# Attention products in four phases of 32-row contractions, with token products between them

**Profile.** How to read it: one execution, slowest core, us unless ns; L and a number is a source line. 1 busy time by engine, 2 the same in 40 slices (tenths; PEclk the granted TensorE clock), 3 DMA queues, 4 the chain that set the end, 5 groups by cost and what they waited for, 6 DMA issues and landing times. The chain is left out here.

```text
span 3268.5 us, 76735 instructions
## 1 busy us (share of the span) xinstructions
PE 3152.3 (96%) x29568; PEld 1983.7 (61%) x29568; DVE 1991.5 (61%) x3378; ACT 1261.5 (39%) x2043; POOL 1062.1 (32%) x1878
## 2 busy tenths in 40 slices
PE   4999999999999999999999999999999858999998
PEld 4666666666666666666666666666666544555554
DVE  4465565555565655655565656556555596777776
ACT  2434344443434344443434343444434262222221
POOL 1122222222122222222222222222221235776776
PEclk8999999999999999999999999999999979999999
DMA  4213131222223131212222131213222105247222
GB/s 160 80 70 110 67 105 67 105 77 95 95 77 114 67 105 67 105 71 101 80 92 102 70 115 67 105 67 105 72 100 81 59 33 200 57 151 263 70 62 67
DMA packets 148617, 306.81 MB, mean 94 GB/s; under 512 B 37628, under 2 KB 38396, under 8 KB 146144
## 3 DMA queue, kind: packets, MB, share of 16 engines
q1 hardware_dynamic: 109152, 253.68, 22.2%
q0 software_dynamic: 39424, 52.57, 5.1%
HBM read 213.45 MB, written 178.96 MB: 120 GB/s over the span
## 5 line engine op out<-in xcount | busy, mean ns | idle before, releaser
L412 PE MATMUL turn_ps<-wT_hi,qkv_hi_sb 128*128 128x384 f16 x1536 | 502.5, 327 | 3.5 <-DVE wT_lo L726 1.2
L413 PE MATMUL turn_ps<-wT_lo,qkv_hi_sb 128*128 128x384 f16 x1536 | 502.0, 327 | 0.0
L414 PE MATMUL turn_ps<-wT_hi,qkv_lo_sb 128*128 128x384 f16 x1536 | 501.5, 327 | 0.0
L412 PE MATMUL wide_ps<-tok_hi_sb,x_hi 128*128 128x512 f32 x864 | 356.2, 412 | 10.3 <-DVE x_lo L707 10.3
L707 DVE TENSOR_TENSOR x_lo<-x_raw_sb,x_hi 128x768 fp32r<-128x768 f32 x144 | 139.8, 972 | 343.2 <-ACT x_hi L589 343.2
L414 PE MATMUL wide_ps<-tok_hi_sb,x_lo 128*128 128x512 f32 x864 | 341.7, 395 | 0.0
L413 PE MATMUL wide_ps<-tok_lo_sb,x_hi 128*128 128x512 f32 x864 | 341.6, 395 | 0.0
L610 ACT ACTIVATE kT_sb<-turn_ps,qkv_b_sb,down_sb 64x384 f32<-64x384 f32 x384 | 256.4, 668 | 110.7 <-PE turn_ps L414 106.8
L921 POOL TENSOR_TENSOR kept<-coef,xf_sb 128x3 f32<-128x3 f32 x48 | 9.2, 192 | 849.6 <-DVE xf_sb L762 849.6
L1330 PE MATMUL prod<-w_hi_sb,xT_hi 128*128 128x512 f16 x704 | 267.4, 380 | 0.2 <-DVE xT_lo L1282 0.2
L1331 PE MATMUL prod<-w_lo_sb,xT_hi 128*128 128x512 f16 x704 | 267.3, 380 | 0.0
(11 more groups left out here) (218 smaller groups left out, 6204.4 us busy)
## 6 DMA issues: line engine op xcount, KB each, us to landing
x_raw_sb<-in_patches SPq DMA_DIRECT2D x144, 384.0 KB, 5.3
token_rows<-xf_sb SPq DMA_DIRECT2D x48, 774.0 KB, 5.9
token_rows<-resid_sb SPq DMA_DIRECT2D x48, 768.0 KB, 3.6
out_rows<-resid_sb SPq DMA_DIRECT2D x48, 768.0 KB, 4.1
shift_scratch<-bd SPq DMA_DIRECT2D x48, 384.0 KB, 2.4
bd<-shift_scratch SPq DMA_DIRECT2D x192, 96.0 KB, 2.2
piece<-in_expert_pieces SPq DMA_DIRECT2D x48, 341.5 KB, 3.2
w_raw_sb<-in_expert_wT SPq DMA_DIRECT2D x16, 1024.0 KB, 6.2
```

The lines of the kernel that those rows point to most:

```text
L412: pe.matmul(out, a_hi, b_hi, start=first, stop=False)
L413: pe.matmul(out, a_hi, b_lo, start=False, stop=False)
L414: return pe.matmul(out, a_lo, b_hi, start=False, stop=last)
```

**Timings so far.**

| what | before |
|---|---|
| median of 3 runs | 3270.84 us (3269.67 to 3272.19) |
| the profiled execution's own time | 3270.31 us |
| its span in the trace | 3268.5 us |
| granted TensorE clock, mean | 0.985 |
| PE busy | 3152.3 us (96%), 29568 instructions |
| PE weight loads busy | 1983.7 us (61%) |
| DVE busy | 1991.5 us (61%) |
| ACT busy | 1261.5 us (39%) |
| POOL busy | 1062.1 us (32%) |

**Task.**

```python
h = _L0_tok_ref(x, L0_tok_w, L0_tok_b, 16)             # (32 images, 576 positions, 512)
# inside the attention: i, j are images, b a position, n a head
attn_score = (AC + BD) * scale
attn_prob = jax.nn.softmax(attn_score, axis=1)
attn_vec = jnp.einsum('ijbn,jbnd->ibnd', attn_prob, v_h)
attn_out = jnp.einsum('ibe,de->ibd', attn_vec, Wo)
```

**Modification.**

`attend` contracts 32 rows instead of 128: one product for each quad, so 96 for 24, each with 32 columns instead of 128. They come in four phases; in phase `turn`, quad q works on chunk (turn + q) mod 4, so that the four quads of a phase write four different banks. A phase waits for the one before it. Between two phases stand two of the 18 products of token tile 2 of the next group, after the last phase the remaining 12; before, all 18 stood behind the attention products. ACT's first read of the result waits for the last phase, where before it waited for each chunk. DVE turns the probabilities with one instruction over 128 partitions instead of four over 32, and the probability buffer holds no zeros any more.

```diff
-            def attend(g):
+            def attend(g, turn):
-                pe.wait_ge(s["v_ready"], TPG * g + TPG)
-                pe.wait_ge(s["probsT_ready"], QUADS * g + QUADS)
-                for c in range(DC):
-                    if c >= 2:
-                        pe.wait_ge(s["qk_ready"], 2 * DC * g + c + 5)
-                    else:
-                        pe.wait_ge(s["bd_ready"], g + 1)
+                if turn == 0:
+                    pe.wait_ge(s["v_ready"], TPG * g + TPG)
+                    pe.wait_ge(s["probsT_ready"], g + 1)
+                    pe.wait_ge(s["qk_ready"], 2 * DC * g + 2 * DC)
+                    pe.wait_ge(s["bd_ready"], g + 1)
+                else:
+                    pe.wait_ge(s["pv_turned"], (DC - 1) * g + turn)
+                for t in range(TPG):
                     for par in range(2):
-                        head = 2 * c + par
-                        for t in range(TPG):
-                            blk = ((c // 2 * TPG + t) * 2 + c % 2) * 2 + par
-                            last = pe.matmul(attn_bank(c)[par * DH:(par + 1) * DH, t * P:(t + 1) * P],
-                                             v[:, t, head * DH:(head + 1) * DH], probsT[:, blk, :], start=True, stop=True)
-                    last.then_inc(s["pv_mm"], 1)
+                        for q in range(QUADS):
+                            c, rows = (turn + q) % DC, slice(q * IMAGES, (q + 1) * IMAGES)
+                            head, blk = 2 * c + par, ((c // 2 * TPG + t) * 2 + c % 2) * 2 + par
+                            last = pe.matmul(attn_bank(c)[par * DH:(par + 1) * DH, t * P + q * IMAGES:t * P + (q + 1) * IMAGES],
+                                             v[rows, t, head * DH:(head + 1) * DH], probsT[rows, blk, :], start=True, stop=True)
+                last.then_inc(s["pv_turned" if turn < DC - 1 else "pv_mm"], 1)
...
-                attend(i)
+                attend(i, 0)
+                for turn in range(1, DC):
+                    if not last:
+                        tokenize_part(i + 1, False, 2, slice(2 * turn - 2, 2 * turn))
+                    attend(i, turn)
                 if not last:
-                    tokenize(i + 1, False, (2,))
+                    tokenize_part(i + 1, False, 2, slice(2 * DC - 2, TOK_PRODUCTS))
                 project(i, last, (0, 1))
...
             def attention_hi(g, c):
-                act.wait_ge(s["pv_mm"], DC * g + c + 1)
+                act.wait_ge(s["pv_mm"], g + 1)
...
-                for q in range(QUADS):
-                    rows = slice(q * IMAGES, (q + 1) * IMAGES)
-                    dve.transpose(probsT[rows, :, rows], scores[rows, :, :]).then_inc(s["probsT_ready"], 1)
+                dve.transpose(probsT[:], scores[:]).then_inc(s["probsT_ready"], 1)
...
-            hold(first, "probsT", [P, BLOCKS, P])
+            hold(first, "probsT", [P, BLOCKS, IMAGES])
```

More of the change, by code:

```diff
@@ L29 @@
 KC = CHANNELS * PATCH * PATCH // P
+TOK_PRODUCTS = 3 * KC
 HEADS, DH = 8, 64
@@ L160, in _ @@
             dve.wait_ge(projected, 1)
-            dve.wait_ge(zeroed, 4)
+            dve.wait_ge(zeroed, 3)
             for par in range(2):
@@ L260, in _ @@
             pool.memset(sb["kT"][:], 0.0).then_inc(zeroed, 1)
-            pool.memset(sb["probsT"][:], 0.0).then_inc(zeroed, 1)
         @block.tensor
@@ L384, in tower @@
             qk_mm qk_ready bd_mm bd_ready bd_stored bd_shifted v_mm v_ready ac_mm sum_ready max_ready centred exped
-            rowsum_ready inv_ready probs_ready probsT_ready pv_mm attn_his attn_los out_mm h2_ready stats2_ready
+            rowsum_ready inv_ready probs_ready probsT_ready pv_turned pv_mm attn_his attn_los out_mm h2_ready stats2_ready
             coef2_work coef2_ready xf_ready gate_mm logits_added logits_read gate_maxed gate_centred
@@ L414, in three, with tokenize_part @@
                 return pe.matmul(out, a_lo, b_hi, start=False, stop=last)
-            def tokenize(g, first, tiles):
-                for t in tiles:
+            def tokenize_part(g, first, t, part):
+                if part.start == 0:
                     pe.wait_ge(s["x_los"], TPG * g + t + 1)
@@ L423, in tokenize @@
                         pe.wait_ge(s["v_ready"], TPG * g + t - 1)
[L424 to L427, removed]
+                out = wide_ps[:, (t + 1) % 2, :]
+                for n in range(part.start, part.stop):
+                    c, k = n // 3, n % 3
+                    cols = slice(c * P, (c + 1) * P)
+                    x, w = (x_lo if k == 2 else x_hi), sb["tok_lo" if k == 1 else "tok_hi"]
+                    last = pe.matmul(out, x[:, t, cols], w[:, c, :], start=n == 0, stop=n == TOK_PRODUCTS - 1)
+                if part.stop == TOK_PRODUCTS:
                     last.then_inc(s["tok_mm"], 1)
+            def tokenize(g, first, tiles):
+                for t in tiles:
+                    tokenize_part(g, first, t, slice(0, TOK_PRODUCTS))
             def turn_u(g, first):
@@ L777, in scores_max @@
                 dve.wait_ge(s["bd_shifted"], 16 * QUADS * g + 16 * QUADS)
-                wait(dve, s["probsT_ready"], QUADS * g)
+                wait(dve, s["probsT_ready"], g)
                 dve.tensor_add(scores[:].rearrange("p (a k) j -> p a k j", a=2),
@@ L795, in turn_probs @@
                 dve.wait_ge(s["probs_ready"], g + 1)
-                wait(dve, s["pv_mm"], DC * g)
-                for q in range(QUADS):
-                    rows = slice(q * IMAGES, (q + 1) * IMAGES)
-                    dve.transpose(probsT[rows, :, rows], scores[rows, :, :]).then_inc(s["probsT_ready"], 1)
+                wait(dve, s["pv_mm"], g)
+                dve.transpose(probsT[:], scores[:]).then_inc(s["probsT_ready"], 1)
             def attention_lo(g):
```

**Forecast.** TensorE was taken as the bound where the change acts; 0.5 us for entries plus 0.64 of waiting is 1.14 us, times 47 groups 54 us: 3325 us, range 3275 to 3395.

**Outcome.** Run time stayed within half a per cent, up by 0.42%.

| what | before | after |
|---|---|---|
| median | 3271.61 us (6 runs) | 3284.54 us (6 runs, 3283.64 to 3286.47) |
| ratio to the kernel before | | 1.0042, 95% interval 1.0029 to 1.0055 |
| span of the profiled execution | 3268.5 us | 3284.7 us |
| granted TensorE clock, mean | 0.985 | 0.984 |
| PE records | 29568 | 36480 |

The account below looks back on a forecast made before the run.

Parts of the forecast that it names:

- TensorE's stream sets the time here, and the shorter turning on DVE is worth nothing: In a middle group TensorE runs from token products to projection without a wait, so shorter turning on DVE removes nothing.
- The shorter records win nothing, since records that rotate over four strips are 15.4 ns apart: Attention products: 192 records at the content scores' 15.4 ns take 2.96 us, against 2.99 for 48 before; nothing won.
- Three more entries cost 0.87 us, part of it hidden, say 0.5: Attention products entered and left four times a group: three more times 0.29 us, 0.87, taken as 0.5 since part may hide.
- 0.2 for the way out: Leaving the attention products for token products costs about 0.2 us, beside about 0.09 for entering.
- The projection waits 0.64 us for DVE: Projection may start 3.64 us after the last phase, with 12 token products, about 3.0 us, behind it: 0.64 us waiting.
- The way in which it was to end on the other side: Records cost 8 ns (1.5 us, 1.45 less) and extra entries hide wholly: 0.8 us less a group, 3233 us; faster 0.11.

**Why the prediction was right in direction and wrong in size.**

The prediction said 3325 us, 54 us more, from 1.14 us a group; measured are 3284.5 us, 12.9 more, and the trace shows 0.33 us a group.

**Main cause of the outcome.** Cutting each attention product into four of 32 rows makes the records shorter, but here they come in four phases, each waiting for the one before, and the three boundaries between phases eat what the shorter records win. With the four phases one behind the other and no token products between them, the kernel took 3270.6 us, ratio 1.0000 to the kernel before: 0.42 us a group won by shorter records, 0.38 lost to three waits of 0.13 us. The token products that the change puts at the boundaries then make it slower. They hide the wait, but switching to them and back costs 0.20 us beyond their own time, 0.07 more than the wait, at each boundary. And 12 token products in place of 18 cover the work of ACT and DVE on the attention result, so that the output projection waits 0.13 us. Together this is 0.35 us a group, 16.5 us for 47 of them; from that run to the changed kernel the time rises by 13.9 us, to 3284.5. Three more entries of the same kind (from token products into attention products and back), added alone, cost 36.2 us more, 0.26 us each, of which about 0.07 is the phase cut in two; with one product in place of two at each boundary the projection's wait was gone and the kernel took 3277.3 us.

Point by point:

- *TensorE's stream sets the time here, and the shorter turning on DVE is worth nothing*: right for the 47 groups that have token products. Turned in four instructions again, 3 us longer in each group, the changed kernel took 3286.3 us, its ratio to the kernel before 1.0048 against 1.0042 with intervals that overlap widely. The prediction overlooked the last group, where the attention products start 0.10 us after the turning ends: 3 us, once.
- *The shorter records win nothing, since records that rotate over four strips are 15.4 ns apart*: this failed. The content scores, from which the 15.4 ns came, have 64 moving columns and four strips by columns; the new products have 32 moving columns and rotate over four strips of rows and two of columns. Counted in the same way, from the first record to the next product of another kind, they cost 13.6 ns each, though each phase has an end of its own; inside a phase they start 11 ns apart. The four phases take 2.62 us where the stream took 3.04: 0.42 won, times 47 is 20 us. The value of a row of another shape was taken over as it was.
- *Three more entries cost 0.87 us, part of it hidden, say 0.5*: right in mechanism, close in size. They cost 0.61 us, 0.20 each. The kernel before already showed this price: 0.09 us over the pace on the way in, and 0.10 on the way out, from the first token product behind the stream (1019.19) to this one:

```profile
1019.53 0.40 PE L413 MATMUL wide_ps<-tok_lo_sb,x_hi 128*128 128x512 f32 x1
```

The forecast had 0.2 for the way out, since it took a pace of 0.23 us for one of 0.233 over 18 products and added 0.05 by which 48 records at 62 ns fall short of the stream's 3.04; and its discount to 0.5 stood on no row. The Trainium skill, page "TensorEngine Tiling (Array Packing)", section "Tiling Modes", says that a change of the tiling mode drains TensorE; the trace agrees in that each change lengthens the stream by these amounts, but no run here tells a drain from other costs of the change.

- *The projection waits 0.64 us for DVE*: right in mechanism, wrong in size: 0.13 us. The chain of ACT and DVE was carried over with its old pace, 3.19 us from ACT's first start to DVE's end, and a start 0.45 us after the products. In the old trace ACT's later chunks waited each for their own products, so its pace was that of TensorE. Once all products are there, ACT's two pairs of chunks start 0.94 us apart and not 1.30, the chain takes 2.81 us, and it starts 0.25 us after the last record.

So the wrong 0.81 us a group are 0.42 of records taken too dear and 0.51 of a chain taken too long, less 0.11 of entries taken too cheap. The way in which it was to end on the other side, records that cost 8 ns (1.5 us for all four phases) and entries that hide wholly, came only in part: the phases took 2.62 us, and the entries did not hide. The direction was right by less than the forecast had it: 0.61 and 0.13 us lost stood against 0.42 won, which the prediction had put at nothing.

What stays open: why a boundary costs what it does. The runs price it with products between (0.20 us over the products' own time) and without (0.13 us over a phase's own), but change the shape of the products, the type of the token products' data and the wait at once. No run leaves out the phases' wait for one another, so what 32-row products would win without it is not shown.

**What to carry to other kernels.**

When products are cut so that they overlap, price the boundaries as well as the products: here four phases of 0.65 us in place of one stream of 3.04 paid for three waits of 0.13 us and nothing else. Filling a wait with other work on the same engine pays only if switching to that work and back costs less than the wait; 0.13 us of waiting was cheaper than 0.20 us of switching. And a chain's length read from an old trace is only an upper bound if its links waited for their producer: take the pace of links whose input was already there.

**What was not expected of the hardware.**

- 128x64 products on the two halves of the array's columns overlap even across chunks: 0.055 us from record to record in the stream, 0.11 where one half is alone. Split into chunks of 12 records with token products between, the same 48 took 4.3 us in place of 3.04. The Trainium skill, page "TensorEngine Tiling (Array Packing)", section "Tiling Modes", says that different tiles can load weights and multiply in parallel; the trace agrees with a factor of two, and shows that at the start and end of each chunk the pairing is missing unless the next chunk's products come directly behind.
- f32 products of 32 rows, 64 weight columns and 32 moving columns, rotating over eight tiles, start about 11 ns apart on average, and a following phase that waits for them starts 0.29 us after their last row, where a token product that does not wait starts after 0.16.
- DVE's turning takes the same time for 128 partitions (0.98 us) as for 32 (3.97 us for four instructions).
